# Phase A re-ordered, one LayerNorm root behind the attention's last exponential, sixteen first experts in one run, and GpSimd's zeros behind a scatter

## The chip, the cores and the metric

The kernel runs on one core of a Trainium2 chip. The metric is the device time of one execution in microseconds (us). Five engines work beside each other and wait for one another by semaphores: TensorE (PE: matrix products and transposes into PSUM), VectorE (DVE), ScalarE (ACT: activation functions, each from a function table that has to be loaded), GpSimd (POOL) and SyncE (SP, which issues transfers). Each engine takes its own instructions in the order in which they are written.

## The reference

The input x has 32 sequences of 256 rows of 128 values, 8192 rows in all. Six sub-layers follow one another, each on the LayerNorm of x:

```
x = x_in
x = x + 0.5 * quant_ffn(LN(x))      # rows quantised to int8 by their largest value, one 128x128 product
x = x + edges_attn(LN(x))           # see below
x = x + 0.5 * quant_ffn(LN(x))      # the same weights again
x = x + 0.5 * moe(LN(x))            # 8 experts, each row to its top 2, 256 rows each, in groups of 1024 rows
x = x + local_attn(LN(x))           # 16 heads over pieces of the sequence
x = x + 0.5 * moe(LN(x))

def quant_ffn(l):                   # q() rounds to int8
    return q(l) @ q(rhs) * scale(l) * scale(rhs)

def edges_attn(d):
    enc   = nystrom(d)[0] + d       # a landmark attention, of sequence 0 alone, added to every sequence
    data  = (enc[0] @ wq) @ (enc[0] @ wk).T / sqrt(32)
    alpha = softmax(segment_sum(adj_vals * data[adj_rows, adj_cols], adj_rows))   # over 256 rows
    xl    = alpha[:, None] * (d @ wv_w + wv_b)
    sw    = sigmoid(-xl) ** 2
    return xl * 2 * sw + 2 * enc * (1 - sw)
```

An expert computes `(gelu(t @ w0) * (t @ w1)) @ wo` with 688 hidden values.

## The kernel before

x stays in SBUF the whole time as a tile X of 128 partitions by 64 tiles of 128 values. The 64 tiles make eight groups of eight tiles (1024 rows each); a group is also a group of the mixture of experts.

**Phase A** (about 29 to 262 us) does the first quantised layer, the LayerNorm after it and the adjacency matrix. For each group the functions first_pe, first_dve, first_act and a POOL part issue the same steps in an order that is written out by hand. DVE quantises the normalised rows xq (lines L413 to L417; POOL rounds them, L446), PE turns them (L455), DVE copies the turned rows (L425), PE multiplies them in two halves of four tiles (L465, "product 0" and "product 1"), DVE scales each half (L431) and adds to X (L438), then takes the sums of the next LayerNorm (L332 to L342). ACT takes the root (L356), DVE the reciprocal (L346), ACT writes the normalised rows xn (L362). From xn of the group before, PE makes landmark means (L489) that DVE copies (L483). Beside this run 16 "edge columns" per group: a column is 128 edges; for it two one-hot tiles are made, by DVE (L1717, L1719) or, for the columns in the list TAKEN, by ACT (L1730 a square, L1734 a ReLU), and PE multiplies them into the adjacency matrix in four passes (L1446). Behind some columns PE multiplies zeros (L1441, counted by the table LULL). Early steps of the landmark attention ("early") and, in the last group, convolution bands ("bands", L1357, L1359) are on PE too. Both products of a group go through one PSUM bank (`side`), so product 1 waits until DVE has scaled product 0 (semaphore q_half).

**Phase B** (to about 376 us) ends the landmark attention and the edges' softmax.

**Rounds.** From then on the program is a row of rounds R = -2, -1, 0, 1, ..., 10 (FIRST = -2; -1 and 0 are called FILL). In round R, group R+2 gets the edges' layer ("e") and the second quantised layer ("q"), group R the first experts ("m0"), group R-1 the local attention, group R-2 the second experts ("m1"). A steady round takes about 232 us: the attention, then the eight m1 experts, then the eight m0 experts. Each expert has three slots, one for each pair of hidden blocks; slot i is 3 times the expert plus the pair. In a slot PE multiplies (L908, L911), ACT takes the gelu (L837, L839), DVE multiplies the two halves (L795, L797, "hid"); at the end of an expert PE multiplies the hidden rows back (L876), and its result is turned (L886), copied (L815, L819) and stored to memory (YE). The work of the other layers is put into these slots by tables: `b.put((18, qq[0]), ...)` issues part qq[0] in slot 18, before that slot's own instruction of the engine. "root" below is the square root of a LayerNorm on ACT; it needs another function table than the exponential or the gelu, so two table loads of ACT go with it.

Each run of experts drains at its end (the last two results are turned, copied and stored with nothing beside them). Rounds -1 and 0 each have a run of eight m0 experts, with the e, q and routing work of groups 1 to 3 in their slots. In round 0 POOL gathers the experts' results of group 0 ("c0", L743), after which DVE adds them to X.

In round -2 POOL fills sixteen halves of the attention's operand tiles with zeros (L2342, L2343) and then the ones (L2347 to L2350), before the edges' work of group 0.

## Time and profile before

| what | value |
|---|---|
| median of 3 runs | 2450.24 us (2449.69 to 2452.5) |
| the profiled execution | 2459.05 us, of it 2457.2 us the span |
| mean granted TensorE clock in it | 0.932 of full speed |
| busy: PE, DVE, ACT, POOL | 82%, 57%, 49%, 26% of the span |
| the chain that ended last: PE, DVE, ACT | 53%, 21%, 13% of the span |

The span is the stretch from the first to the last instruction of the profiled execution; the little around it is in the execution's own time. The chain is followed back from the last instruction: PE's share says how much of the span would follow PE directly.

### The profile page before, as it was taken

The page shows a single profiled execution, that of the slowest core. Times are in us where ns is not written, and L with a number is a line of the kernel's source. Part 1 is how long each engine was busy: PE and PEld are TensorE (multiplying, and loading weights), DVE is VectorE, ACT ScalarE, POOL GpSimd, SP SyncE. Part 2 cuts the span into 40 slices and gives each one's busy share as a digit, 9 for nine tenths or more (in the row PEclk, how much of TensorE's full clock was granted, in tenths as well). Part 3 has the DMA queues.
Part 4 walks back from the last instruction along what each step waited for, and adds up shares of the span by engine and source line. Part 5 has one row for each costly group of instructions (what it writes and reads, how often), then busy time and mean ns, then how long its engine had stood idle before and what let it go on. Part 6 is the DMA issues. An engine that isn't in the chain of part 4 may idle for free.

```text
span 2457.2 us, 38274 instructions
## 1 busy us (share of the span) xinstructions
PE 2027.2 (82%) x13466; PEld 1601.4 (65%) x13466; DVE 1398.3 (57%) x3917; ACT 1204.0 (49%) x2574; POOL 647.6 (26%) x664
## 2 busy tenths in 40 slices
PE   3877872588788788998899899989998999789884
PEld 2666552476557556876787678667866876666763
DVE  4776626453556675566656665756584365355522
ACT  3665313444446456555645654665464546245421
POOL 3111003323130133234223332332243133022052
PEclk9899875799899999999999999999999999899987
DMA  7100000112211322322132213223222312312121
GB/s 237 50 1 1 2 0 0 32 43 63 59 46 43 74 53 62 86 56 57 57 92 63 67 50 80 70 57 72 65 63 65 90 52 65 84 41 56 37 64 47
DMA packets 228943, 141.24 MB, mean 57 GB/s; under 512 B 116489, under 2 KB 206732, under 8 KB 228754
## 3 DMA queue, kind: packets, MB, share of 16 engines
q1 hardware_dynamic: 174320, 85.60, 14.3%
q0 software_dynamic: 16960, 34.74, 4.9%
q10 hardware_dynamic: 37474, 18.46, 2.7%
q8 instruction: 109, 1.79, 0.3%
q14 instruction: 80, 0.66, 0.1%
HBM read 82.48 MB, written 57.16 MB: 57 GB/s over the span
## 4 chain that ended last, share of the span: by engine, by line
PE 53%; DVE 21%; ACT 13%; issue 6%; DMA 4%; POOL 2%; SPq 2%; ACTq 0%; POOLq 0%; DVEq 0%
PE PS L908 15%; PE PS L876 9%; PE PS L1207 4%; PE PS L1170 3%; PE PS L1188 3%; PE PS L1193 3%; DVE AR L1085 2%; ACT AR L362 2%; PE PS L1446 2%; ACT AR L1141 2%; DVE xnT L1269 2%; DVE small L332 2%; DVE AR L795 2%; PE PS L911 2%; ACT xn L362 1%
## 5 line engine op out<-in xcount | busy, mean ns | idle before, releaser
L908 PE MATMUL PS<-AR,W 128*128 128x256 f32 x2560 | 637.6, 396 | 31.4 <-DVE AR L795 16.2
L795 DVE TENSOR_TENSOR AR<-AR,PS 128x512 f32<-128x512 f32 (+1 forms) x384 | 228.6, 597 | 616.4 <-ACT AR L837 496.2
L908 PEld LDWEIGHTS PS<-AR,W 128*128 128x128 f32 x2560 | 486.5, 199 | 99.7 <-DVE AR L797 18.5
L837 ACT ACTIVATE AR<-PS 128x512 f32<-128x512 f32 (+1 forms) x384 | 200.9, 525 | 540.4 <-PE PS L908 415.2
L1141 ACT ACTIVATE AR<-PS 128x512 f32<-128x512 f32 x512 | 303.6, 600 | 227.8 <-PE PS L1193 222.4
L1085 DVE TENSOR_REDUCE AR<-PS 128x2 f32<-128x512 f32 x512 | 335.1, 688 | 134.1 <-PE PS L1170 130.1
L876 PE MATMUL PS<-AR,WO 128*128 128x256 f32 (+1 forms) x1536 | 356.9, 382 | 0.0
L876 PEld LDWEIGHTS PS<-AR,WO 128*128 128x128 f32 (+1 forms) x1536 | 295.0, 193 | 42.5
L1170 PE MATMUL PS<-AR 128*128 128x256 bf16 x1024 | 202.4, 284 | 42.1 <-DVE AR L1085 26.0
L743 POOL DMA_INDIRECT AR<-YE,gidx1c x128 | 129.0, 1008 | 381.8 <-issue 278.8
L743 POOL DMA_INDIRECT AR<-YE,gidx x128 | 128.6, 1005 | 346.8 <-ACT AR L1141 303.3
L1188 PE MATMUL PS<-AR 128*128 128x256 bf16 x1024 | 202.5, 280 | 13.6 <-ACT AR L1141 11.4
L1193 PE MATMUL PS<-AR,pick 128*128 128x256 bf16 x1024 | 198.6, 276 | 0.0
L726 POOL DMA_INDIRECT XE<-AR,sidx x128 | 130.8, 1022 | 256.3 <-DVE AR L795 128.3
L726 POOL DMA_INDIRECT XE<-xn,sidx x128 | 125.5, 981 | 211.5 <-ACT AR L1141 119.7
L1446 PE MATMUL PS<-AR 128*128 128x256 f32 x512 | 135.8, 416 | 52.1 <-ACT AR L1734 51.9
L1170 PEld LDWEIGHTS PS<-AR 128*128 128x128 bf16 x1024 | 99.2, 118 | 102.0 <-DVE AR L1085 51.8
L1446 PEld LDWEIGHTS PS<-AR 128*128 128x128 f32 x512 | 102.2, 208 | 74.6 <-DVE AR L1719 27.1
L1207 PE MATMUL PS<-AR 128*32 128x256 f32 x2048 | 140.0, 392 | 8.1 <-ACT AR L1141 8.1
L1188 PEld LDWEIGHTS PS<-AR 128*128 128x128 bf16 x1024 | 102.6, 117 | 49.8 <-ACT AR L1141 43.0
L362 ACT ACTIVATE AR<-X,small 128x128 f32<-128x128 f32 x248 | 102.4, 489 | 18.3 <-DVE small L347 17.5
L1193 PEld LDWEIGHTS PS<-AR,pick 128*128 128x128 bf16 x1024 | 101.7, 99 | 7.4
(357 smaller groups left out, 2717.7 us busy)
## 6 DMA issues: line engine op xcount, KB each, us to landing
AR<-XE SPq DMA_DIRECT2D x128, 128.0 KB, 2.2
YE<-AR ACTq DMA_DIRECT2D x128, 128.0 KB
AR<-QD SPq DMA_DIRECT2D x384, 32.0 KB
QD<-AR SPq DMA_DIRECT2D x8, 768.0 KB, 5.2
AR<-KD SPq DMA_DIRECT2D x64, 96.0 KB
W<-in_L_ffn_w_kernel_dram SPq DMA_DIRECT2D x2, 2560.0 KB, 13.4
OD<-AR SPq DMA_DIRECT2D x128, 36.0 KB
X<-in_L_attn_dense_dram SPq DMA_DIRECT2D x8, 512.0 KB, 4.2
```

The costliest lines, as they stand in the source:

```text
L726: pool.indirect_dma_start(rows_of(p, g), bass.IndirectOffsetOnAxis(ap=sidx[tab][:, k, t:t + 1], axis=0), rows[:, t, :], None, bounds_check ...
L743: pool.indirect_dma_start(yg[:, k, t, :], None, results_of(p, g), bass.IndirectOffsetOnAxis(ap=at[:, k, t:t + 1], axis=0), bounds_check=E ...
L795: ins = dve.tensor_tensor(hf[:, cols], gl[i % 2][:, cols], H[:, 2 * (i % 2) + 1, cols], ALU.mult)
L876: mm = pe.matmul(Y[:, 0, 0:CAP], WO[rows, e, b, :], hid[e % 2][rows, b, :], start=(b == 0), stop=(b == HBLK - 1))
L908: mm = pe.matmul(H[:, b0, b * CAP:(b + 1) * CAP], w0[:, e, hb * P:(hb + 1) * P], xeT[e % 2], start=True, stop=True)
L1085: dve.tensor_reduce(mx[c % 2][:, :, b], score_bank(c, b).rearrange("p (h q) -> p h q", h=2), AX.X, ALU.max).then_inc(S["a_mx"], 1)
L1141: act.activation(EX[:, li, :], H[:, 2 + i % 2, :], ACT.Exp, scale=A_SCALE).then_inc(S["a_ex"], 1)
L1170: mm = pe.matmul(score_bank(c, b)[:, h * 256:(h + 1) * 256], keys(c, P, h, b), queries(c, b), start=True, stop=True)
L1188: pe.matmul(o[:, h * 256:(h + 1) * 256], keys(c, P, h, b), queries(c, b), start=(h == 0), stop=False, skip_group_check=True)
L1193: mm = pe.matmul(o.rearrange("p (h q t) -> p q h t", h=2, q=2)[:, q], pick[:, q * PB + b:q * PB + b + 1].broadcast_to([P, P]), MP[c % 2].r ...
L1207: mm = pe.matmul(Y[32 * j:32 * j + 32, 0, r * 256:(r + 1) * 256], VA[c % 2][:, 4 * r + j, h, :], EX[:, 4 * r + j, h * 256:(h + 1) * 256], ...
L1446: mm = pe.matmul(H[:, u, 0:SEQ], ER[:, q, u * P:(u + 1) * P], EV[:, q, :], start=False, stop=False)
```

## The change

Four edits stand in one diff.

1. Phase A: product 1 goes to another PSUM bank, so the two products of a group follow each other without q_half. DVE's one-hot tiles, the copies and the scaling are put in another order, so are PE's columns, ACT makes its squares one column ahead in three buffers, the early steps on ACT come before its columns 2 to 7, and eight zero products per group are left instead of fourteen.
2. Rounds 1 to 5: the sums of the edges' LayerNorm (for group R+2) move into the attention's slots 58 and 61, its root behind the last exponential. The parts of the second quantised layer each move one slot later on DVE and ACT (on PE they stay).
3. Rounds -1 and 0: their sixteen experts are one run without a drain between.
4. POOL: the sixteen zero fills move from round -2 to behind the scatters of round -1, with a semaphore of their own (a_zero).

In DVE's order in a steady group of phase A of the kernel before, L346/L347 are the reciprocal for the rows xq, L483 the landmark copy, L1717/L1719 one-hot tiles, L425 the copy of the turned rows, L431 the scaling, L438 the addition:

```order
L483 COPY AR<-PS 128x128 [waits lm_mm]
L1719 TENSOR_SCALAR AR<-AR 128x256 [waits ed_mm]
L1717 TENSOR_SCALAR AR<-AR 128x256 [waits ed_mm]
L425 TENSOR_SCALAR xnT<-PS 128x1024 [waits q_tr]
L1719 TENSOR_SCALAR AR<-AR 128x256 [waits ed_mm]
L431 SCALAR_TENSOR_TENSOR tmp<-PS,small,RS 128x128 [waits q_mm]
L431 SCALAR_TENSOR_TENSOR tmp<-PS,small,RS 128x128 x3
L1719 TENSOR_SCALAR AR<-AR 128x256 [waits q_ch,ed_mm]
L431 SCALAR_TENSOR_TENSOR tmp<-PS,small,RS 128x128 [waits q_mm]
L431 SCALAR_TENSOR_TENSOR tmp<-PS,small,RS 128x128 x3
L438 TENSOR_TENSOR X<-X,tmp 128x1024 [waits q_ch]
```

The same place in the changed kernel, where the lines have moved by three to five (L487, L428, L434 and L442 are L483, L425, L431 and L438 of before):

```order
L487 COPY AR<-PS 128x128 [waits lm_mm]
L428 TENSOR_SCALAR xnT<-PS 128x1024 [waits q_tr]
L1724 TENSOR_SCALAR AR<-AR 128x256 [waits ed_mm]
L1722 TENSOR_SCALAR AR<-AR 128x256 [waits ed_mm]
L1724 TENSOR_SCALAR AR<-AR 128x256
L1724 TENSOR_SCALAR AR<-AR 128x256 [waits ed_mm]
L434 SCALAR_TENSOR_TENSOR tmp<-PS,small,RS 128x128 [waits q_mm]
L434 SCALAR_TENSOR_TENSOR tmp<-PS,small,RS 128x128 x3
L434 SCALAR_TENSOR_TENSOR tmp<-PS,small,RS 128x128 [waits q_mm]
L434 SCALAR_TENSOR_TENSOR tmp<-PS,small,RS 128x128 x3
L442 TENSOR_TENSOR X<-X,tmp 128x1024 [waits q_ch]
```

The copy of the turned rows now stands directly behind the landmark copy, and the two scalings follow each other with no one-hot tile between.

In DVE's order in the m1 experts of a steady round before, L413 to L421 quantise the rows of the second quantised layer, L795 is hid of a slot, L981 to L983 belong to the local attention's front:

```order
L795 TENSOR_TENSOR AR<-AR,PS 128x256 [waits m_gl]
L797 TENSOR_TENSOR AR<-AR,PS 48x256
L413 TENSOR_REDUCE small<-AR 128x8 [waits ln_xn]
L417 TENSOR_SCALAR AR<-AR,small 128x128 x7
L421 TENSOR_SCALAR AR<-AR 128x1024 [waits q_t]
L795 TENSOR_TENSOR AR<-AR,PS 128x512 [waits m_gl]
L981 TENSOR_TENSOR xn<-tmp,AR 128x1024 [waits a_hi]
L982 CAST AR<-xn 128x8x128 [waits a_ch]
L983 TENSOR_TENSOR AR<-xn,AR 128x8x128 [waits a_ch]
L795 TENSOR_TENSOR AR<-AR,PS 128x512 [waits m_gl]
L425 TENSOR_SCALAR AR<-PS 128x1024 [waits q_tr]
```

The same place in the changed kernel:

```order
L799 TENSOR_TENSOR AR<-AR,PS 128x256 [waits m_gl]
L801 TENSOR_TENSOR AR<-AR,PS 48x256
L799 TENSOR_TENSOR AR<-AR,PS 128x512 [waits m_gl]
L416 TENSOR_REDUCE small<-AR 128x8 [waits ln_xn]
L420 TENSOR_SCALAR AR<-AR,small 128x128 x7
L424 TENSOR_SCALAR AR<-AR 128x1024 [waits q_t]
L985 TENSOR_TENSOR xn<-tmp,AR 128x1024 [waits a_hi]
L986 CAST AR<-xn 128x8x128 [waits a_ch]
L987 TENSOR_TENSOR AR<-xn,AR 128x8x128 [waits a_ch]
L799 TENSOR_TENSOR AR<-AR,PS 128x512 [waits m_gl]
L801 TENSOR_TENSOR AR<-AR,PS 48x256
L428 TENSOR_SCALAR AR<-PS 128x1024 [waits q_tr]
```

The quantising has moved behind the hid of slot 18 and now runs straight into the attention's front; the copy of the turned rows has moved behind the hid of slot 20.

In ACT's order at the end of the attention before, L1141 is the exponential, L1126 the copy of the attention's output, L837 a gelu, L356 the root:

```order
L1141 ACTIVATE AR<-PS 128x512 [waits a_slot]
L1126 COPY AR<-PS 128x16x16 [waits a_pv]
L812 COPY AR<-PS 128x256 [waits m_xt,a_od0]
L837 ACT_TABLE_LOAD [waits m_hid]
L837 ACTIVATE AR<-PS 128x512 [waits m_h]
L812 COPY AR<-PS 128x256
L356 ACT_TABLE_LOAD
```

The same place in the changed kernel:

```order
L1145 ACTIVATE AR<-PS 128x512 [waits a_slot]
L356 ACT_TABLE_LOAD
L356 ACTIVATE small<-small,epsc 128x8 [waits ln_var]
L1130 COPY AR<-PS 128x16x16 [waits a_pv]
L816 COPY AR<-PS 128x256 [waits m_xt,a_od0]
L841 ACT_TABLE_LOAD [waits m_hid]
L841 ACTIVATE AR<-PS 128x512 [waits m_h]
L816 COPY AR<-PS 128x256
```

The root with its table load stands between the last exponential and the output's copy, and the gelu's table is loaded once behind it.

The diff, cut to its core:

```diff
+        def product_bank(where, h):
+            return PS[:, 0, :] if where is FIRST_Q and h == 1 else where[1]
...
-                ch.wait()
+                if h == 1 or where is ROUND_Q:
+                    ch.wait()
...
                 if h == 0:
                     pe.wait_ge(S["q_qT"], n + 1)
-                else:
+                elif where is ROUND_Q:
                     pe.wait_ge(S["q_half"], n + 1)
...
+            beside(NS)
             if n is not None:
                 out(NC - 1, 3)
...
-        LULL = {1: 2, 2: 2, 8: 6, 10: 4}
+        LULL = {2: 2, 8: 4, 10: 2}
...
         def edges_act(act, g, lo, hi):
-            for j in range(lo, hi):
-                if j not in TAKEN:
-                    continue
...
+            for j in mine[:1]:
+                square(j)
+            for j, follows in zip(mine, mine[1:] + [None]):
+                n = ones_made(g, j)
+                if follows is not None:
+                    square(follows)
                 act.wait_ge(S["ed_mm"], EG * g + j + 1)
                 act.wait_ge(S["ed_sq"], n)
...
         def round_dve, one(R):
+                if R.i == 0:
+                    return
...
-                    b.put(*zip((12, 13, 39, 46), started.pop()))
+                    b.put(*zip((12, 13, 46, 46), started.pop()))
...
+                if R.i > 0 and R.has(2):
+                    le = ln_dve(dve, L_MAIN + R.norm("e", 2), R.g(2))
+                    b.put((58, le[0]), (61, le[1]))
                 attend_dve(dve, n, ch, b)
-                if R.i in FILL:
-                    experts_dve(dve, R.after().heavy("m0", 0), fill(R))
+                if R.i == -1:
+                    for N in (R, R.after()):
+                        experts_dve(dve, N.after().heavy("m0", 0), fill(N))
                     return
...
-                          (13, lq_[0]), (14, lq_[1]), (15, lq_[2]), (18, qq[0]), (20, qq[1]), (21, qq[2]), (22, qq[3]))
+                          (13, lq_[0]), (14, lq_[1]), (17, lq_[2]), (19, qq[0]), (21, qq[1]), (22, qq[2]), (23, qq[3]))
...
         def round_act, one(R):
+                if R.i > 0 and R.has(2):
+                    le = ln_act(act, L_MAIN + R.norm("e", 2), R.g(2), xn2)
+                    b.put((NS, le[0]))
...
-                        b.put((1, le[0]), *zip((3, 3, 4, 4), le[1:]), (5, te[0]), (6, te[1]))
+                        b.put(*zip((3, 3, 4, 4), le[1:]), (5, te[0]), (6, te[1]))
...
-                    b.put((10, ee[0]), (11, ee[1]), (11, ee[2]), (15, lq_[0]),
-                          (16, lambda: act.wait_ge(S["e_fin"], ge + 1)), *zip((16, 16, 17, 17), lq_[1:]))
+                    b.put((10, ee[0]), (11, ee[1]), (11, ee[2]), (16, lq_[0]),
+                          (17, lambda: act.wait_ge(S["e_fin"], ge + 1)), *zip((17, 17, 18, 18), lq_[1:]))
...
         def round_pe, one(R):
-                if R.i in FILL:
-                    experts_pe(pe, [(0, R.after().heavy("m0", 0), fill(R))], R.g(1))
+                if R.i == -1:
+                    experts_pe(pe, [(0, N.after().heavy("m0", 0), fill(N)) for N in (R, R.after())], run_of(R))
                     return
...
             def operands():
-                pool.wait_ge(S["alpha"], 1)
                 for k in range(DEPTH):
                     for tile in (KA[k].rearrange("p g t -> p (g t)"), QA[k]):
                         f = tile.bitcast(F32)
-                        ch.link(pool.memset(f[32:64, :], 0.0))
-                        ch.link(pool.memset(f[64:P, :], 0.0))
+                        zeros.link(pool.memset(f[32:64, :], 0.0))
+                        zeros.link(pool.memset(f[64:P, :], 0.0))
...
         def round_pool, one(R):
                 if R.i == FIRST:
-                    operands()
                     rest()
...
+                    if R.i == -1:
+                        operands()
...
                     if R.i == 0:
-                        sp.wait_ge(S["a_ones"], ONES)
+                        sp.wait_ge(S["a_zero"], ZEROS)
...
         def first_act(g):
+                early_act(act, g)
                 edges_act(act, g, 2, 8)
-                early_act(act, g)
...
         def first_dve(g):
-                edges_dve(dve, g, 2, 6)
                 qq[1]()
-                edges_dve(dve, g, 6, 7)
+                edges_dve(dve, g, 2, 5)
                 qq[2]()
-                edges_dve(dve, g, 7, 8)
                 qq[3]()
                 hold(dve, S["x_done"], g + 1)
                 l2[0]()
                 l2[1]()
-                edges_dve(dve, g, 8, 10)
+                edges_dve(dve, g, 5, 7)
                 l2[2]()
-                edges_dve(dve, g, 10, 16)
+                edges_dve(dve, g, 7, 16)
...
         def first_pe(g):
-                edges_pe(pe, g, 0, 1)
                 if EARLY.get(g) == "turn":
                     early_pe(pe, g)
                 if not isinstance(g, int) or g > 0:
                     lm_pe(pe, g - 1)
-                edges_pe(pe, g, 1, 3)
+                edges_pe(pe, g, 0, 1)
                 qq[0]()
+                edges_pe(pe, g, 1, 2)
                 qq[1]()
+                qq[2]()
                 if EARLY.get(g) != "turn":
                     early_pe(pe, g)
-                edges_pe(pe, g, 3, 5)
+                edges_pe(pe, g, 2, 5)
                 if isinstance(g, int) and g == NG - 1:
                     bands_pe(pe)
-                qq[2]()
                 edges_pe(pe, g, 5, 16)
```

## Rows read from the trace of the kernel before

**Rows 1.** The page's busy time of each engine.
```profile
PE 2027.2 (82%) x13466; PEld 1601.4 (65%) x13466; DVE 1398.3 (57%) x3917; ACT 1204.0 (49%) x2574; POOL 647.6 (26%) x664
```
**Rows 2.** Windows: start:end, length; busy time (instructions) per engine; PE clock, DMA.
```profile
139.26:167.34 28.08, 22.35 (x114) 17.57 (x114) 20.36 (x75) 17.05 (x39) 3.62 (x1) 0.94 0.00 1
222.23:254.97 32.74, 27.93 (x142) 22.87 (x142) 19.00 (x64) 13.70 (x32) 3.88 (x1) 0.90 0.00 1
931.00:1005.00 74.00, 65.81 (x337) 55.47 (x337) 48.09 (x109) 45.77 (x95) 20.82 (x20) 0.98 0.19 52
```
**Rows 3.** Timeline, ACT: start, length, line [idle before <- releaser]: phase A's first xn rows.
```profile
55.57 3.19 ACT L362 ACTIVATE xn<-X,small 128x128 f32<-128x128 f32 x8
```
**Rows 4.** Timeline, DVE, a steady group of phase A; the last row the last group.
```profile
144.17 1.66 DVE L417 TENSOR_SCALAR tmp<-AR,small 128x128 f32<-128x128 f32 x8
...
156.14 0.69 DVE L425 TENSOR_SCALAR xnT<-PS 128x1024 bf16<-128x1024 bf16 x1 [1.57 <-PE PS L455]
...
161.05 1.13 DVE L431 SCALAR_TENSOR_TENSOR tmp<-PS,small,RS 128x128 f32<-128x128 f32 x4 [2.03 <-PE PS L465]
...
247.53 1.13 DVE L431 SCALAR_TENSOR_TENSOR tmp<-PS,small,RS 128x128 f32<-128x128 f32 x4 [7.46 <-PE PS L465]
```
**Rows 5.** Timeline, PE, the same steady group.
```profile
139.40 3.42 PE L1446 MATMUL PS<-AR 128*128 128x256 f32 x8 [3.36 <-ACT AR L1734]
142.65 0.60 PE L1441 MATMUL PS<-AR 128*128 128x256 bf16 x4
...
158.89 1.89 PE L1446 MATMUL PS<-AR 128*128 128x256 f32 x8
```
**Rows 6.** Timeline, DVE, group 0's second quantised layer in round -2.
```profile
391.12 3.96 DVE L417 TENSOR_SCALAR AR<-AR,small 128x128 f32<-128x128 f32 x8
...
398.76 0.68 DVE L425 TENSOR_SCALAR AR<-PS 128x1024 bf16<-128x1024 bf16 x1
```
**Rows 7.** Timeline, POOL: first of the sixteen zero fills, and behind round -1's scatters.
```profile
382.86 0.94 POOL L2342 MEMSET AR<- 32x1024 f32 x1 [0.16 <-POOL small L1695]
...
482.82 2.49 POOL L587 TENSOR_TENSOR AR<-AR,xg 128x512 f32<-128x512 f32 x2 [30.41 <-PE PS L557]
```
**Rows 8.** Timeline, PE, across the seam of the two first runs.
```profile
541.36 2.75 PE L876 MATMUL PS<-AR,WO 128*128 128x256 f32 x12
...
562.91 3.62 PE L908 MATMUL PS<-AR,W 128*128 128x256 f32 x16
...
570.70 3.62 PE L908 MATMUL PS<-AR,W 128*128 128x256 f32 x16
580.77 0.66 PE L886 MATMUL PS<-ident,AR 128*128 128x128 f32 x2 [6.45 <-ACT AR L815]
```
**Rows 9.** Timeline, POOL, the first of group 0's sixteen gathers.
```profile
551.70 1.05 POOL L743 DMA_INDIRECT AR<-YE,gidx  x1 [25.79 <-DMA YE<-AR]
```
**Rows 10.** Timeline, ACT, the first m1 slots of round 3.
```profile
934.90 1.28 ACT L356 ACT_TABLE_LOAD   x1
```
**Rows 11.** Timeline, PE, m1 slots of round 3.
```profile
940.01 5.38 PE L908 MATMUL PS<-AR,W 128*128 128x256 f32 x16 [2.78 <-DVE AR L795]
...
987.81 0.41 PE L886 MATMUL PS<-ident,AR 128*128 128x128 f32 x2 [1.79 <-ACT AR L815]
...
996.98 0.62 PE L455 MATMUL PS<-identb,AR 128*128 128x128 bf16 x8
...
1004.21 0.39 PE L465 MATMUL PS<-qrhs,AR 128*128 128x128 bf16 x4
```
**Rows 12.** Timeline, ACT, the gelu of slot 18 there.
```profile
994.96 0.60 ACT L837 ACTIVATE AR<-PS 128x512 f32<-128x512 f32 x1 [0.94 <-PE PS L908]
```
**Rows 13.** Timeline, DVE, the quantising of round 3 and what follows.
```profile
992.84 1.22 DVE L413 TENSOR_REDUCE small<-AR 128x8 f32<-128x1024 f32 x1
...
996.96 0.69 DVE L795 TENSOR_TENSOR AR<-AR,PS 128x512 f32<-128x512 f32 x1
...
1000.68 0.68 DVE L795 TENSOR_TENSOR AR<-AR,PS 128x512 f32<-128x512 f32 x1
```

More of the change, by code:

```diff
@@ L251, in build @@
         EV = ar.take((DEEP, SEQ))
-        apart = [ar.take((SEQ,)) for _ in range(2)]
+        apart = [ar.take((SEQ,)) for _ in range(3)]
         zrow = ar.take((SEQ,), BF16)
@@ L464, in product @@
                     u = h * HT + t
-                    mm = pe.matmul(side[:, t * P:(t + 1) * P], qT[:, u * P:(u + 1) * P], qrhs[:, :],
+                    mm = pe.matmul(product_bank(where, h)[:, t * P:(t + 1) * P], qT[:, u * P:(u + 1) * P], qrhs[:, :],
                                    start=True, stop=True)
@@ L1722, in edges_act, with square @@
         def edges_act(act, g, lo, hi):
-            for j in range(lo, hi):
-                if j not in TAKEN:
-                    continue
-                q, n = j % DEEP, ones_made(g, j)
-                if n > 2:
-                    act.wait_ge(S["ed_a"], n - 2)
-                act.activation(apart[n % 2], iota, ACT.Square,
-                               bias=nerf[:, bass.ds(EG * g + j, 1)]).then_inc(S["ed_sq"], 1)
+            mine = [j for j in range(lo, hi) if j in TAKEN]
+            def square(j):
+                n = ones_made(g, j)
+                if n > 3:
+                    act.wait_ge(S["ed_a"], n - 3)
+                act.activation(apart[n % 3], iota, ACT.Square,
+                               bias=nerf[:, bass.ds(EG * g + j, 1)]).then_inc(S["ed_sq"], 1)
+            for j in mine[:1]:
+                square(j)
+            for j, follows in zip(mine, mine[1:] + [None]):
+                n = ones_made(g, j)
+                if follows is not None:
+                    square(follows)
                 act.wait_ge(S["ed_mm"], EG * g + j + 1)
                 act.wait_ge(S["ed_sq"], n)
-                act.activation(ER[:, q, :], apart[n % 2], ACT.Relu, bias=one_c[:, 0:1],
+                act.activation(ER[:, j % DEEP, :], apart[n % 3], ACT.Relu, bias=one_c[:, 0:1],
                                scale=-1.0).then_inc(S["ed_a"], 1)
@@ L2326, in one @@
                 N = R.after()
-                experts_pe(pe, [(1, R.heavy("m1", -2), b), (0, N.heavy("m0", 0), heavy(N))], R.g(1))
+                experts_pe(pe, [(1, R.heavy("m1", -2), b), (0, N.heavy("m0", 0), heavy(N))], run_of(R))
             rounds(pe, one)
-        ONES = 4 * DEPTH + 2 * 4
+        ONES = 2 * 4
+        ZEROS = 4 * DEPTH
         def ones_pool(pool):
             ch = Chain(pool, S["a_ones"], 0)
+            zeros = Chain(pool, S["a_zero"], 0)
             def operands():
-                pool.wait_ge(S["alpha"], 1)
                 for k in range(DEPTH):
@@ L2355, in round_pool @@
         def round_pool(pool):
+            operands, rest = ones_pool(pool)
             def one(R):
@@ L2388, in one @@
                 if R.i == FIRST:
-                    operands, rest = ones_pool(pool)
-                    operands()
                     rest()
```

34 lines of the change are left out of this document (21 added, 13 removed).

## The prediction, made before the changed kernel was run

> **What bounds the kernel now.** I read the page's busy times first: PE is busy 82% of the span, so most of what follows is about what PE waits for [rows 1]. Then I cut windows at places that the four edits touch [rows 2]. In a steady group of phase A (139.26 to 167.34, from one start of the xn rows to the next) PE is busy 22.35 of 28.08 us and DVE 20.36: neither is the bound, they wait for each other. In the m1 experts of round 3 (931 to 1005) PE is busy 65.81 of 74: it is the bound, and a late piece in a slot shows as a wait of PE. Then I read the timelines inside these windows, for DVE and PE in phase A [rows 4, 5], for the start of the rounds [rows 6, 7], for the seam of the two first runs [rows 8, 9] and for the m1 slots [rows 10 to 13].
>
> **Phase A.** The seven intervals between the first xn rows (55.57) and the last (254.97) take 199.4 us [rows 2, 3]. In a steady one DVE stands still for 28.08 - 20.36 = 7.7 us; two of the waits are 1.57 us for the turn ahead of L425 and 2.03 us ahead of L431, where product 1 came behind edge columns that PE had been given first [rows 4]. The new order puts L425 directly behind the landmark copy and the products next to each other, so these two go, and so does most of the wait for the landmarks, which no longer follow column 0. What is late next is PE: its work is 22.35, less six zero products of 0.15 us (0.60 for four), so 21.4 [rows 2, 5]. To that I add one gap of 2 us, of the size of the waits just named: ACT's one-hot tiles for columns 2 and 4 now stand behind its early copy, which waits for PE's early product. So a period of 23.5 us, and 7 x 23.5 = 164.5, which is 34.9 less. The first group gains one difference of periods, 28.08 - 23.5 = 4.6. In the last group the wait of 7.46 us behind the bands leaves DVE's chain [rows 4], and that gain is already in the seventh period; but PE still does the bands, now between columns 4 and 5, so its columns end later behind the last xn rows: I take 5.4 of the 7.46 back, the rest lying in PE's own idle time. Phase A: -34.9 - 4.6 + 5.4 = -34. Written out for a period p this is 8p - 222, so the bounds are -43 (p = 22.4, PE's work and 1 us) and -18 (p = 25.5, a third of DVE's 7.7 us gone).
>
> **The start of the rounds.** While POOL fills zeros (from 382.86, sixteen fills), the eight scalings L417 take 3.96 us against 1.66 in phase A [rows 4, 6, 7]; that is 2.3, and the short operations around it about 1 more by the same ratio. With the fills gone the quantising ends some 3.3 us earlier, and the sums of the next LayerNorm no longer stand between it and L425 at 398.76, about 1.6 more. This is on the chain to group 0's routing: -5, bounds -3 and -6. The fills lie behind round -1's scatters, where POOL was idle for 30.41 us [rows 7], and their readers come in round 0, so their own 16 us cost nothing on POOL. What they do to DVE there is bounded from the same rows: nothing, or 0.58 of 16 us if hid slowed like L417; since PE is the bound there I take 0, and up to +5.
>
> The row shows 3.96 us for work that takes 1.66 with POOL quiet. The Trainium skill (GPSIMD Engine Reference, Key points) says that GpSimd contends with VectorE where VectorE runs in a two-port mode or reads two tensors from SBUF. Hid reads one operand from PSUM, so by that rule the fills cost nothing beside the experts and the sum below stays at -6; by the row's ratio carried over to hid, with DVE as the bound, it would be -1.
>
> **Sixteen experts in one run.** PE no longer drains and refills at the seam. But the gather of group 0 waits for all eight stores of the first run: it starts at 551.70, released by the last store, 7.6 us behind PE's product at 541.36 + 2.75 = 544.1 [rows 8, 9]. In one run an expert's result is stored two experts later, and an expert takes 7.8 us there (562.91 to 570.70) [rows 8]. So the eighth store is issued 15.6 us behind 544.1, and with 2 us for it to land the gather starts near 562: +10. That gather is waited for already: at 580.77 PE has stood 6.45 us for L815, which on ACT is behind the root of the LayerNorm that needs the combined rows [rows 8]. This piece keeps its slot, so its end moves by the full 10; PE, there earlier by the drain, only waits longer. Value +10, bounds +5 and +11.
>
> **The edges' root.** In slot 1 of the m1 run ACT loads the root's table (1.28 us), takes the root and loads the gelu's again, and PE waits 2.78 us for the hid behind it [rows 10, 11]. Behind the last exponential one of the loads is saved and the other lies mostly in ACT's wait for the last output; I leave 0.4 there. So -2.4 in each of rounds 1 to 5; bounds -2.8 and 0 (if the edges' transfers end later than that anyhow).
>
> **The second quantised layer, one slot later on DVE and ACT but not on PE.** Round 3 as the example, in times of before. The quantising began at 992.84, behind the hid of slot 17, ended at 996.96, and PE's turn in slot 20 came at 996.98 without a wait; product 1 was issued at 1004.21 [rows 11, 13]. Now it comes behind the hid of slot 18. The gelu of slot 18 stood at 994.96 [rows 12], and has four xn rows in front that had been a slot earlier: 1.6 us, half of the 3.19 of eight [rows 3]. So gelu to 997.2, hid to 997.9, quantising (4.1) to 1002.0, and the turn at 1002, where PE had arrived by 996.98: a wait of up to 5. Then DVE runs straight on into the attention's front (from 997.65 to 1000.68 before: 3.0) and only then does the hid of slots 19 and 20, each some 0.7 to 0.8, and L425: 1007.4; product 0 follows. Product 1, in slot 22, waits for the scaling behind the hid of slot 21, and that for the gelu of PE's own slot 21: slot (1.9), gelu (0.6), hid (0.7), four scalings (1.13 [rows 4]) make 1012.2. That is 8.0 behind 1004.21. The root, one slot later, frees PE of the 1.79 us at 987.81 [rows 11], which is within this reckoning, since ACT and not PE sets gelu 18. I give back 1 for shorter waits behind it: +7 in each of rounds 1 to 5, bounds 0 (PE finds other work ready) and +8. What would hide it is a PE that could go on past the waiting turn; in program order the gelu of slot 20 and its own products stand behind it.
>
> **Sum.** -34 - 5 + 10 + 5 x (7 - 2.4) = -34 - 5 + 10 + 23 = -6. On the profiled execution, 2459.05, that is 2453; its time lies 8.8 above the median 2450.24, and I carry the same difference over: 2444.
>
> **Rivals.**
> *The late slots cost nothing.* If ACT's rows and DVE's hid come early enough for PE's slot 20, the 7 us vanish and only the -2.4 stays: -34 - 5 + 10 - 12 = -41, 2409. For it: DVE is busy only 48.09 of 74 us in that window and ACT 45.77 [rows 2]. Against it: the quantising ended 0.02 us ahead of the turn already, so one slot has no cover. Chance 0.23.
>
> *Phase A stays on PE at the lower clock, and the rounds' losses win: slower than before.* Eight passes, two columns, take 3.42 us behind a wait of 3.36, and 1.89 in a stretch without one [rows 5], so a column at the lower level costs 0.77 more; the granted clock was 0.94 in that group, 0.90 in the last [rows 2]. If columns 2 to 7 all wait for ACT's tiles behind the early copy, PE has its long wait there, runs the columns behind it at 1.2 GHz, and the period only falls to 25.5; with the late slots at their full 8: -18 - 5 + 10 + 5 x (8 - 2.4) = +15, 2465. By the forecast's other terms (-5, +10, +23, so +28) it decides from the period at which phase A gives less than 28: 222 - 8p = 28, p = 24.3. For it: fourteen zero products become eight, and PE's work and the period leave one another little room. Against it: the long waits of before go with the old order. Chance 0.27.
>
> The rows show both levels of TensorE in one group, the lower behind an idle stretch. The Trainium skill (TensorE: Matmul & The Clock Gate, Part 1) says that the gate's default is the lower level and that activity releases it; by that rule fewer zeros in the gaps speak for the second rival (2465) and a denser period for the forecast (2444).
>
> *The seam doesn't matter.* If the gather's end is covered, the +10 goes: -16, 2434. Against it stands the 6.45 us that PE already waits. This lies within the forecast's own range and has 0.08 of its chance.
>
> **How the numbers follow.** Chances: the forecast 0.50 (its own range 2432 to 2456), first rival 0.23, second 0.27. The range for 8 in 10 goes from 2405 to 2468, which the bounds of phase A (25 us apart) and of the late slots (five times 8) ask for. A measurement here can tell about 0.2%, 4.9 us, from no change: between 2445.3 and 2455.1. The first rival is faster in all of its part, the forecast in about half of its (0.26), and no change in 0.16 and slower in 0.08 of it; the second is slower in 0.22 and unchanged in 0.05. So faster 0.49, same 0.21, slower 0.30.
>
> **What would show it.** In the changed profile: xn rows every 23 to 24 us in phase A and phase B starting near 232 instead of 266; eight scalings of 1.7 us in round -2; the first gather near 523 (552 less 39 for phase A and the start, plus 10); no wait for a hid in slot 1 of the m1 run; a wait of PE of 2 us or more at the turn L459 and at product 1 (L469) in rounds 1 to 5. The forecast is wrong if phase A's period is 25 or more, or if L459 and L469 show no wait in the rounds.

## The result: 0.27% slower

The changed kernel takes 2454.86 us (median of 18 runs, 2443.54 to 2460.44), the one before 2447.86 in the same sessions (18 runs, 2437.64 to 2452.5). The ratio is 1.0027, 95% interval 1.0016 to 1.0038: 6.6 us slower, where 6 us faster had been forecast.

Single executions of either kernel lie up to some 10 us from the median, and the two profiled ones happen to lie on opposite sides: the one before 11 above its median (2459.05), the changed one 7 below (2447.86). So the two spans differ by 11 us the wrong way round. Parts are therefore read from the traces at points that match, and priced by the ratios of timed runs. One execution among all those below, of 7022.61 us, is left out of every figure.

The page of the changed kernel, the busy time of each engine, which answers to [rows 1], and the span:

```profile
span 2446.1 us, 38170 instructions
...
PE 2014.9 (82%) x13418; PEld 1595.4 (65%) x13418; DVE 1392.1 (57%) x3917; ACT 1190.8 (49%) x2569; POOL 646.8 (26%) x664
```

Windows of the changed kernel (start:end, length, busy time of each engine, granted clock): two steady groups and the last group of phase A, cut like [rows 2] at starts of the xn rows, and the rest to the end of phase A:

```profile
123.13:146.57 23.44, 21.17 (x113) 17.07 (x112) 20.18 (x75) 16.19 (x39) 3.62 (x1) 0.97 0.00 1
146.57:169.06 22.49, 20.23 (x117) 17.19 (x116) 20.26 (x75) 16.20 (x40) 6.57 (x2) 0.92 0.01 1
192.30:218.80 26.50, 26.50 (x138) 21.92 (x138) 19.93 (x67) 13.25 (x32) 3.88 (x1) 0.89 0.00 1
218.80:230.42 11.62, 11.62 (x64) 10.17 (x63) 1.50 (x4) 6.36 (x17) 0.00 (x0) 0.95 0.01 2
```

A steady group fell from 28.08 to about 23; the first xn rows start at 51.62 instead of 55.57 [rows 3], the last at 218.80 instead of 254.97, so the seven intervals take 167.2 instead of 199.4, 23.9 each. PE and DVE are both busy over 85% of a group now.

The group that [rows 10] to [rows 13] call round 3 is round 2: the turns of rounds 2 and 3 of the kernel before start at 996.98 and 1229.02. Round 3 shows the same there, 1.79 us of wait at L886 and none at the turn and at product 1:

```profile
1219.84 0.41 PE L886 MATMUL PS<-ident,AR 128*128 128x128 f32 x2 [1.79 <-ACT AR L815]
...
1229.02 0.62 PE L455 MATMUL PS<-identb,AR 128*128 128x128 bf16 x8
...
1236.24 0.39 PE L465 MATMUL PS<-qrhs,AR 128*128 128x128 bf16 x4
1236.47 1.95 PE L908 MATMUL PS<-AR,W 128*128 128x256 f32 x8
```

The timeline of PE in the m1 experts of round 3 of the changed kernel:

```profile
1201.28 0.41 PE L871 MATMUL PS<-ident,AR 128*128 128x128 f32 x2 [1.99 <-ACT AR L823]
...
1205.48 0.41 PE L890 MATMUL PS<-ident,AR 128*128 128x128 f32 x2 [0.34 <-ACT AR L819]
1209.62 0.84 PE L459 MATMUL PS<-identb,AR 128*128 128x128 bf16 x8 [3.72 <-DVE AR L424]
1210.25 2.02 PE L912 MATMUL PS<-AR,W 128*128 128x256 f32 x4
1212.07 1.06 PE L915 MATMUL PS<-AR,WT 128*112 128x256 f32 x2
...
1216.15 1.89 PE L912 MATMUL PS<-AR,W 128*128 128x256 f32 x8
1220.55 0.61 PE L469 MATMUL PS<-qrhs,AR 128*128 128x128 bf16 x4 [2.51 <-DVEq L439]
1220.95 3.22 PE L912 MATMUL PS<-AR,W 128*128 128x256 f32 x8
...
1224.23 1.03 PE L912 MATMUL PS<-AR,W 128*128 128x256 f32 x4
1225.09 0.59 PE L915 MATMUL PS<-AR,WT 128*112 128x256 f32 x2
```

The turn (L459) waits 3.72 us and product 1 (L469) 2.51; a wait at both was forecast. Two things were not in the reckoning. PE also waits 1.99 us at L871, for the copy of a store (L823) that stands behind the xn rows on ACT; that takes up the 1.79 us at L886 of before, of which 0.34 are left. And the passes right behind the two long waits take longer: four of L912 2.02 us against 1.03 a little later, two of L915 1.06 against 0.59, eight of L912 3.22 against 1.89. Behind product 1 that is not so in every round: with the same wait of 2.51 us, the eight passes take 3.45 and 3.22 us in rounds 2 and 3, and 1.95 in rounds 4 and 5.

The same stretch, from a product of the edges' layer (L577, L581) to the first passes of the seventh expert, in windows of the kernel before and then of the changed one:

```profile
1195.80:1242.58 46.78, 44.60 (x232) 38.06 (x233) 31.23 (x74) 26.27 (x57) 11.33 (x11) 1.00 0.22 55
```
```profile
1172.07:1228.34 56.27, 47.71 (x233) 40.28 (x233) 29.85 (x68) 26.27 (x57) 11.26 (x11) 0.94 0.25 55
```

It takes 9.5 us longer. PE's idle time grows from 2.2 to 8.6, which is 6.4; its busy time grows by 3.1 for the same instructions, with the granted clock at 0.94 instead of 1.00. In rounds 2, 4 and 5 of the same execution the stretch takes 56.50, 54.87 and 54.73 us.

Between the two traces the changed kernel is ahead by 36.2 us at the last xn rows, 46.2 at the first scatter of POOL (384.79 against 430.99), 37.9 at the first gather (513.81 against 551.70), and then gives it back: at the first exponential of the attention in rounds 3, 4 and 5 it is ahead by 21.4 (1064.98 against 1086.35), 14.2 and 8.4. Not all of the 46.2 comes from the edits: 5.4 are won in phase B, which none of them touches. From the end of phase A to the quantising of group 0 it takes 116.87 us at a granted clock of 0.83 in the changed kernel's trace and 122.22 at 0.79 in the trace of before; but the run with 64 products below, which is the changed kernel up to there, takes 121.09 at 0.80.

### The profile page after: what moved, and what is told of

It is laid out like the page before. It is cut to its first block, busy times and chain, and to the rows that moved or that the text cites. A ratio compares the mean times of both kernels' runs of the same rounds, so it can differ in the third digit from the quotient of the medians.

```text
span 2446.1 us, 38170 instructions
## 1 busy us (share of the span) xinstructions
PE 2014.9 (82%) x13418; PEld 1595.4 (65%) x13418; DVE 1392.1 (57%) x3917; ACT 1190.8 (49%) x2569; POOL 646.8 (26%) x664
## 4 chain that ended last, share of the span: by engine, by line
PE 44%; DVE 10%; ACT 8%; issue 3%; DMA 2%; SPq 2%; POOL 1%; ACTq 0%; POOLq 0%; DVEq 0%
PE PS L912 15%; PE PS L880 9%; PE PS L1212 3%; PE PS L1175 3%; PE PS L1193 3%; PE PS L1198 2%; DVE AR L1089 2%; DVE xnT L1274 2%; ACT AR L1145 2%; PE PS L915 2%; PE PS L1160 1%; ACT AR L362 1%; ACT AR L841 1%; PE PS L679 1%; PE PS L890 1%
## 5 line engine op out<-in xcount | busy, mean ns | idle before, releaser
L912 PE MATMUL PS<-AR,W 128*128 128x256 f32 x2560 | 635.2, 395 | 21.2 <-DVE AR L801 19.6
L799 DVE TENSOR_TENSOR AR<-AR,PS 128x512 f32<-128x512 f32 (+1 forms) x384 | 229.1, 597 | 652.4 <-ACT AR L841 521.7
L912 PEld LDWEIGHTS PS<-AR,W 128*128 128x128 f32 x2560 | 483.3, 198 | 87.0 <-DVE AR L801 24.4
L880 PE MATMUL PS<-AR,WO 128*128 128x256 f32 (+1 forms) x1536 | 358.7, 384 | 0.0
L880 PEld LDWEIGHTS PS<-AR,WO 128*128 128x128 f32 (+1 forms) x1536 | 297.0, 194 | 43.7
L1198 PE MATMUL PS<-AR,pick 128*128 128x256 bf16 x1024 | 199.4, 277 | 0.0
L1451 PE MATMUL PS<-AR 128*128 128x256 f32 x512 | 131.9, 411 | 35.3 <-ACT AR L1746 25.5
```

Of the source, the lines that this page charges most:

```text
L799: ins = dve.tensor_tensor(hf[:, cols], gl[i % 2][:, cols], H[:, 2 * (i % 2) + 1, cols], ALU.mult)
L880: mm = pe.matmul(Y[:, 0, 0:CAP], WO[rows, e, b, :], hid[e % 2][rows, b, :], start=(b == 0), stop=(b == HBLK - 1))
L912: mm = pe.matmul(H[:, b0, b * CAP:(b + 1) * CAP], w0[:, e, hb * P:(hb + 1) * P], xeT[e % 2], start=True, stop=True)
L1198: mm = pe.matmul(o.rearrange("p (h q t) -> p q h t", h=2, q=2)[:, q], pick[:, q * PB + b:q * PB + b + 1].broadcast_to([P, P]), MP[c % 2].r ...
L1451: mm = pe.matmul(H[:, u, 0:SEQ], ER[:, q, u * P:(u + 1) * P], EV[:, q, :], start=False, stop=False)
```

## The experiments

Each is timed against the kernel before, with the ratio's 95% interval; differences from the changed kernel are those of the ratios (1.0027), times 2450.

**The late slots undone.** DVE's and ACT's parts back where they were, all else as changed:

```diff
-(17, lq_[2]), (19, qq[0]), (21, qq[1]), (22, qq[2]), (23, qq[3])    # DVE
+(15, lq_[2]), (18, qq[0]), (20, qq[1]), (21, qq[2]), (22, qq[3])
-(16, lq_[0]), (17, e_fin), *zip((17, 17, 18, 18), lq_[1:])          # ACT
+(15, lq_[0]), (16, e_fin), *zip((16, 16, 17, 17), lq_[1:])
```

> The changed kernel with the second quantised layer's parts back in their old slots (DVE 15, 18, 20, 21, 22; ACT 15 to 17), all else as changed. Theory 1 (the late slots make PE wait at the turn and at product 1, some 7 us in each of rounds 1 to 5): 30 to 35 us faster than the changed kernel, so about 2420 (28 below the kernel before), and no wait of 2 us at the turn or at product 1 in the rounds. Theory 2 (the late slots are hidden, the loss is a lower TensorE clock in phase A): within 4 us of the changed kernel, about 2455.

2405.13 us, ratio 0.9834 (0.9819 to 0.9849): 47 us faster than the changed kernel, with an uncertainty of 5. The first theory holds and was too small. In its trace the turn and product 1 have no wait, and the passes behind them take what they took before.

**Phase A as before**, the rest changed (the diff's hunks of phase A taken back).

> The changed kernel with phase A as before (order, banks, buffers, fourteen zero products). Theory 1 (phase A gives 36 us, as the trace shows): about 36 slower than the changed kernel, 2491. Theory 2 (fewer zero products cost clock in most executions, so that phase A gives only half): 15 to 20 slower, 2473.

2490.44, ratio 1.0175 (1.0158 to 1.0192): 36 us slower than the changed kernel, with an uncertainty of 5, so the new order gives 36, as in the trace.

**Two runs of eight again** (the hunks on the sixteen experts taken back).

> The changed kernel with the sixteen first experts in two runs of eight again. Theory 1 (the eighth store, two experts later, holds up group 0's gather): about 8 us faster than the changed kernel, 2447, the first gather starting some 8 us earlier. Theory 2 (the gather is covered, the saved drain counts): about 2 us slower, 2457.

2441.88, ratio 0.9977 (0.9965 to 0.9989): 12 us faster than the changed kernel, with an uncertainty of 4. The timelines show POOL's first gather; first the changed kernel, then this one:

```profile
513.81 1.05 POOL L747 DMA_INDIRECT AR<-YE,gidx  x1 [33.96 <-DMA YE<-AR]
```
```profile
505.72 1.05 POOL L747 DMA_INDIRECT AR<-YE,gidx  x1 [24.42 <-DMA YE<-AR]
```

8.1 us later in one run, or 9.6 counted from the first scatter, which comes at 384.79 and 386.32. PE's wait behind it, in the changed kernel:

```profile
527.59 3.48 PE L912 MATMUL PS<-AR,W 128*128 128x256 f32 x8 [5.39 <-DVE AR L801]
542.63 0.66 PE L890 MATMUL PS<-ident,AR 128*128 128x128 f32 x2 [11.57 <-ACT AR L819]
```

The 6.45 us of [rows 8] have become 5.39 and 11.57: the one run takes PE to this place earlier, and there it waits for the same rows, which come later.

**The zero fills back in round -2.**

> The changed kernel with GpSimd's sixteen zero fills back in round -2. Theory 1 (they slow the eight scalings of group 0 from 1.7 to 4.0 us on the chain): about 4 us slower than the changed kernel, 2459. Theory 2 (a wait for another engine takes the scalings' place, or the fills cost as much where they now lie): within 2 us, 2455.

2456.33 (median of five), ratio 1.0042 (1.0025 to 1.0059): 4 us slower, with an uncertainty of 5, so the timed runs don't tell the theories apart. The traces show the first. DVE's eight scalings of group 0, first in the changed kernel, then with the early fills:

```profile
349.52 1.66 DVE L420 TENSOR_SCALAR AR<-AR,small 128x128 f32<-128x128 f32 x8
```
```profile
357.45 3.96 DVE L420 TENSOR_SCALAR AR<-AR,small 128x128 f32<-128x128 f32 x8
```

From the start of the quantising to group 0's first edge product it takes 11.00 us with the late fills and 14.67 with the early ones.

**The late slots alone**, on the kernel before.

> The kernel before with only the second quantised layer's parts one slot later on DVE and ACT. Theory 1 (PE meets the turn and product 1 too early by itself, about 10 us in each of rounds 1 to 5, of which some 3 are passes at the lower clock behind the waits): about 50 slower than the kernel before, 2498. Theory 2 (the parts came late only because the other edits had brought PE forward): at most 20 slower, 2468.

2494.7, ratio 1.0196 (1.0171 to 1.0221): 48 us slower by itself, with an uncertainty of 6. So it is not the other edits that make the slots late. The stretch of above, in its window:

```profile
1214.88:1271.96 57.08, 48.53 (x232) 40.91 (x233) 29.84 (x68) 26.27 (x57) 11.27 (x11) 0.91 0.26 57
```

10.3 us longer than before: 6.4 of idle time, 3.9 of the same passes at a granted clock of 0.91. In this trace it is so in each of rounds 2 to 5 (57.04 to 57.23 us).

**The edges' root alone**, on the kernel before.

> The kernel before with only the edges' root behind the last exponential (and its sums in the attention). Theory 1 (one wait of 2.8 us less in each of rounds 1 to 5): 12 to 14 faster than the kernel before, 2435. Theory 2 (the edges' transfers end later than the wait anyhow): within 4 us, 2448.

2441.1, ratio 0.9979 (0.9959 to 0.9999): 5 us faster, with an uncertainty of 5; not the 12 of the forecast. PE's waits in the m1 slots of round 3:

```profile
1164.20 0.66 PE L557 MATMUL PS<-ident,AR 128*128 128x128 f32 x4 [0.81 <-ACT AR L362]
...
1170.23 1.16 PE L1297 MATMUL PS<-wuT,tmp 128*128 128x128 f32 x8 [1.49 <-DVE tmp L1272]
```

The wait for the hid (2.78 us in [rows 11], 2.85 in round 3) is gone, but PE now waits 0.81 us for the edges' rows and 1.49 for the attention's tail, neither of which it waited for before; and the copy ahead of the first expert comes 0.3 later. Round 2 of the same execution goes otherwise. The windows run from the attention's last products to the edges' product that waits for DVE (L577), first round 3 of the kernel before, then rounds 2 and 3 of this run:

```profile
1161.26:1195.80 34.54, 27.97 (x148) 22.76 (x148) 22.34 (x50) 22.16 (x44) 11.77 (x12) 0.95 0.26 70
```
```profile
921.98:953.86 31.88, 26.66 (x149) 21.47 (x149) 20.91 (x41) 20.71 (x43) 11.75 (x12) 1.00 0.27 76
1151.34:1186.13 34.79, 28.34 (x148) 22.62 (x148) 20.91 (x41) 20.83 (x43) 12.23 (x12) 0.95 0.28 71
```

Before, it takes 34.49 to 34.54 us in rounds 2 to 4. Where the granted clock is now 1.00, the stretch is 2.2 to 2.7 us shorter, about the forecast's 2.4; where it is 0.95, it is no shorter. Rounds 4 and 5 of this run are like its round 3 (34.80 and 35.08 us). In the changed kernel's trace it is the other way round: 34.91 in round 2, 32.11 to 32.31 in rounds 3 to 5. What decides it isn't shown.

**PE one slot later too.** The changed kernel with `b.put((21, qq[0]), (22, qq[1]), (23, qq[2]))` on PE.

> The changed kernel with PE's turn and its two products one slot later too (21, 22, 23), so that DVE is again two slots ahead of the turn. Theory 1 (what counts is the distance between DVE's and PE's slots): no wait at the turn nor at product 1, about as fast as with the old slots, 2405, or some 5 less since the wait for L819 behind the root is gone too. Theory 2 (slots 16 to 19 are too full for ACT and DVE wherever PE stands): still 20 or more slower than with the old slots, 2425 or more.

2434.32, ratio 0.995 (0.9929 to 0.9971): 19 faster than the changed kernel, 28 slower than with the old slots, each with an uncertainty of 6. The second theory's time; of the first, the waits at the turn and at product 1 are gone in round 3, but others stand in the place itself. PE's waits in round 3:

```profile
1190.20 0.41 PE L871 MATMUL PS<-ident,AR 128*128 128x128 f32 x2 [1.98 <-ACT AR L823]
1194.40 0.41 PE L890 MATMUL PS<-ident,AR 128*128 128x128 f32 x2 [0.34 <-ACT AR L819]
1202.35 3.46 PE L912 MATMUL PS<-AR,W 128*128 128x256 f32 x8 [2.96 <-DVE AR L799]
```

The last is the hid of slot 19, which now stands behind the quantising and the attention's front in one piece on DVE. In the changed kernel the quantising lay under the wait for the turn, and the front beside the passes behind it.

**ACT's slots back, DVE late** (but for DVE's reciprocal, which goes back to slot 15 with them).

> The changed kernel with only ACT's slots of the second quantised layer's LayerNorm back (15 to 17, DVE's reciprocal in 15); its quantising and scaling on DVE stay late. Theory 1 (two places are to blame: ACT's rows in slots 17 and 18 delay a store's copy and a gelu, some 2 us; DVE's quantising straight ahead of the attention's front delays the turn and product 1, the rest): waits of 2.0 and 0.3 us at L871 and L890 gone, the 1.8 us at L890 back, the turn's wait about 2; 10 to 15 faster than the changed kernel, 2442. Theory 2 (the rows' place is the whole cause): as fast as with all slots back, 2405.

2452.39, ratio 1.0017 (0.9998 to 1.0035): 2.5 us faster than the changed kernel, with an uncertainty of 5, so neither theory's number. ACT's late rows are not the main cause: the 1.99 us at L871 go, the 1.79 us at L890 come back, and the turn still waits (3.46 us in round 3, not the 2 expected).

**The quantising back in slot 18 as well**, only the copy and the scalings late (DVE 15, 18, 21, 22, 23; ACT old).

> The changed kernel with ACT's slots back (15 to 17), DVE's reciprocal in 15 and its quantising in 18, only the copy of the turned rows and the two scalings on DVE late (21, 22, 23). Theory 1 (the quantising behind the hid of slot 18, straight ahead of the attention's front, costs the turn's wait and its slow passes, 5 to 6 us a round; the late scaling costs the wait at product 1 and its slow passes, about 4): no wait at the turn, 2.5 us at product 1; 25 to 30 faster than the changed kernel, 2428. Theory 2 (product 1's wait follows from the late turn alone): as fast as with all slots back, 2405.

2430.88, ratio 0.9926 (0.99 to 0.9952): 25 us faster than the changed kernel, with an uncertainty of 7. In round 3:

```profile
1198.00 0.62 PE L459 MATMUL PS<-identb,AR 128*128 128x128 bf16 x8
...
1203.92 0.40 PE L469 MATMUL PS<-qrhs,AR 128*128 128x128 bf16 x4 [1.06 <-DVE AR L428]
...
1208.78 0.45 PE L469 MATMUL PS<-qrhs,AR 128*128 128x128 bf16 x4 [2.50 <-DVEq L439]
```

The turn has no wait; the late copy and scalings cost 1.06 and 2.50 us of their own, so the first theory holds. So the 47 us split into about 22 for the quantising's slot (against the run before it), 23 for the copy and the scalings (against all slots back), each with an uncertainty of 7 to 8, and little for ACT's.

**Is it the clock, behind the waits?** The changed kernel with PE kept busy ahead of the turn, by products of a bf16 tile whose result the turn overwrites:

```diff
+def kept_warm(R=R):
+    pe.wait_ge(S["x_done"], NG + R.update("e", 2) + 1)
+    for _ in range(28):
+        pe.matmul(SIDE2[:, 0:P], identb[:, :], identb[:, :], start=True, stop=True)
+if ge > 0:
+    b.put((20, kept_warm))
```

> The changed kernel with 28 multiplications of a 128x128 bf16 tile, whose result the turn overwrites, on PE right ahead of the turn in rounds 1 to 5, where it waits 3.7 us. They fit in the wait. Theory 1 (the passes behind the turn run at the lower clock because PE stood still ahead of them, some 2 us in each round): 8 to 10 faster than the changed kernel, 2446, and the passes behind the turn at their full speed. Theory 2 (the wait alone costs, the clock falls for the other waits anyhow): within 3 us of it or slower, 2455.

2456.84, ratio 1.0033 (1.0017 to 1.0049): no gain (1.5 us slower, with an uncertainty of 5), but not decisive. The 28 took only 1.73 us, and PE still stood idle for 2.17 ahead of the turn. The same with 64:

> The changed kernel with 64 instead of 28 multiplications of a 128x128 bf16 tile ahead of the turn in rounds 1 to 5: at the 0.062 us that each took in the run with 28 (1.73 us), 3.9 us, the whole of the wait ahead of the turn. Theory 1 (the passes behind the turn are slow because PE stood still ahead of it): the 12 passes of L880 behind it take 2.75 instead of 3 to 4 us, the pair of L915 0.59 instead of 1.06, and the kernel is 8 to 10 us faster than the changed one, 2446. Theory 2 (they are slow for another reason): the passes stay slow, the time within 3 us, 2455.

2445.9, ratio 0.9989 (0.9969 to 1.0009): 9 us faster than the changed kernel, with an uncertainty of 6. In the trace, PE with 28 and then with 64:

```profile
1209.04 1.73 PE L2342 MATMUL PS<-identb 128*128 128x128 bf16 x28
1212.93 0.62 PE L459 MATMUL PS<-identb,AR 128*128 128x128 bf16 x8 [2.17 <-DVE AR L424]
...
1215.18 4.00 PE L880 MATMUL PS<-AR,WO 128*128 128x256 f32 x12
```
```profile
1209.79 3.74 PE L2342 MATMUL PS<-identb 128*128 128x128 bf16 x64
1213.68 0.62 PE L459 MATMUL PS<-identb,AR 128*128 128x128 bf16 x8 [0.15 <-DVE AR L424]
...
1215.48 2.76 PE L880 MATMUL PS<-AR,WO 128*128 128x256 f32 x12
```

The turn comes no earlier: its wait of 3.72 us is now 3.74 of products and 0.15 of wait. Yet the twelve passes of L880 behind it take 2.76 instead of 4.00. Windows from the turn to product 0 in round 3, of the changed kernel, with 28 and with 64:

```profile
1209.62:1215.70 6.08, 6.08 (x26) 5.05 (x27) 5.13 (x7) 1.13 (x3) 2.66 (x3) 0.72 0.07 21
```
```profile
1212.93:1219.02 6.09, 6.09 (x27) 4.98 (x28) 5.04 (x7) 1.13 (x3) 2.67 (x3) 0.72 0.08 23
```
```profile
1213.68:1218.89 5.21, 4.56 (x27) 3.72 (x27) 5.04 (x7) 1.13 (x3) 1.79 (x2) 1.00 0.09 27
```

So the slow passes at the turn come from PE standing still ahead of it. They cost 1.5 us of PE's time, of which 0.87 are won back: product 0 now waits 0.65 us for the copy of the turned rows. The stretch takes 5.21 us in each of rounds 2 to 5. Five times 0.87 makes some 4 us, which lies within the uncertainty of the timed 9. The passes behind product 1 stay slow, since its wait stays.

**The best of it.** Phase A, the zero fills and the edges' root of the change, with the old slots and two runs of eight:

> The changed kernel without the one run of sixteen experts and with the second quantised layer's parts in their old slots: phase A, the edges' root and the zero fills of the change alone. Theory 1 (the parts add): 2405 less 12 is 2393, 2.2% below the kernel before. Theory 2 (with the slots back the gather's delay is taken up by a later wait): about 2403.

2400.64, ratio 0.9813 (0.9789 to 0.9837), nearer to the second theory. Once more, with the next run beside it:

> The version with phase A, the zero fills and the edges' root of the change, two runs of eight and the old slots, once more beside the last one, for a narrower interval: 2400, about 1.9% below the kernel before; a saving of 8 us against the same version with one run of sixteen (2405), as the traces show at the first gather, or none.

2404.59, ratio 0.981 (0.9785 to 0.9836). Against the version with one run of sixteen (0.9834) that is 5 to 6 us, with an uncertainty of 7. That is not clear of zero, as the 12 found on the changed kernel are, though its first gather, too, starts at 506.4 instead of 515.7. And without the root:

> The kernel before with phase A and the zero fills of the change alone (the edges' root and the second quantised layer in their old places, two runs of eight). Theory 1 (the root behind the last exponential gives nothing: the wait of 2.85 us it takes away comes back at the edges' turn and behind it): within 4 us of the version with the root moved, about 2401. Theory 2 (it gives the 12 us of the prediction): 2412.

2406.55, ratio 0.9828 (0.9801 to 0.9855): 4 us slower than with it, with an uncertainty of 8. It agrees with the 5 found alone, and tells neither of its theories from the other. So phase A is the one edit whose gain is clear of the uncertainty; the fills and the root, 4 to 5 us each, are not. With the three of them the kernel is 1.9% below the one before.

## Why the prediction was wrong, step by step

| step | forecast | timed runs | trace |
|---|---|---|---|
| phase A | -34 | -36 ± 5 | -35.8 (its end at 230.42 instead of 266.25) |
| start of the rounds | -5 | -4 ± 5 (the fills alone) | -4.5 (from group 0's quantising to its first edge product 11.00 instead of 15.46) |
| sixteen in one run | +10 | +12 ± 4 (on the changed kernel), +5 ± 7 (with the old slots) | +9.6 (first scatter to first gather, 129.02 instead of 119.40) |
| edges' root | -12 | -5 ± 5 | -2.7 to +0.5 in a round, by the granted clock |
| late slots | +35 | +47 ± 5 undone, +48 ± 6 alone | +8.0 to +9.7 in rounds 2 to 5, alone +10.3 to +10.5 |
| sum | -6 | +6.6 measured; the steps above add up to +14 | |

The plus and minus come from the intervals of the two ratios compared. The steps sum to 7 us more than was measured for the whole, within what five such uncertainties leave open, so no step of its own is read into it. The late order also holds in round -2, where it saves 1.0 us (with the old slots 12.04 instead of 11.00 in the second row); the prediction has it in its -5, as the sums that no longer stand ahead of L425.

*Phase A was right in size, though its parts missed and made each other good.* The seven intervals give 32.2 us instead of 34.9 (the period is 23.9 where 23.5 was forecast), the first group 4.0 instead of 4.6. The prediction then took 5.4 back for columns that end later behind the last xn rows; that end takes 11.6 us, and took 11.3 before. The bands lie in the last interval instead, in which PE is busy for the whole of its 26.50 us. That the sum is within 2 us is luck in this part. The gap that was put in by estimate is there: PE waits 2.26 us at 143.03 for an ACT one-hot tile behind the early copy:

```profile
140.40 0.38 PE L1446 MATMUL PS<-AR 128*128 128x256 bf16 x2
143.03 4.18 PE L1451 MATMUL PS<-AR 128*128 128x256 f32 x17 [2.26 <-ACT AR L1746]
```

The second rival, a period of 25.5, is refuted. It had the sign right, but not through phase A; its other half, the late slots at their full 8, was still too small for the timed runs.

*The late slots are the step that failed, by size.* The mechanism stands: waits at L459 and L469 in rounds 1 to 5, 3.72 and 2.51 us in round 3. The hand schedule made product 1 8.0 us late, and it is, 48.48 us into the stretch of round 3 instead of 40.44. But that is in part luck: 6.4 of the 8.0 are idle time, and the rest are slower passes, above all behind the turn, which the schedule put at their usual length. From there the prediction gave back 1, for +7. Nothing came back by the end of the stretch; another 1.4 us went to the passes behind product 1, 3.22 us instead of 1.95. [Rows 5] had shown just this, 3.42 against 1.89 us for eight passes, and the prediction used it for phase A but not for the waits that it itself predicted in the rounds. So the term is nearly 10 in this round, and five rounds of it were timed at 47 to 48 where 35 had been forecast.

*The edges' root missed by size too.* The term of -2.4 lay near the favourable bound, and the timed 5 us in five rounds lie nearer to the other, 0. Rounds at a granted clock of 1.00 do give about 2.4, but not only by the wait: there the same passes are also faster (26.66 us instead of 27.97), and new waits, for the edges' rows and the attention's tail, take part of the gain back. At 0.95 they take back all of it; the prediction had named 0 for the edges' transfers, which is another reason.

*The seam was right in its mechanism*: the eighth store holds up the gather. The gather came at 513.81 where 523 had been named, since the lead at the first scatter was 46.2 and not 39. The rival that the seam doesn't matter is refuted on the changed kernel (12 ± 4), and left open beside the old slots. The first rival (late slots at no cost) is refuted by both runs of them.

On the zero fills the hid beside them tells which view holds. In the changed kernel DVE's L799 at 415.56 runs while POOL fills:

```profile
415.56 0.69 DVE L799 TENSOR_TENSOR AR<-AR,PS 128x512 f32<-128x512 f32 x1 [6.30 <-ACT AR L841]
```
```profile
415.47 0.95 POOL L2373 MEMSET AR<- 64x1024 f32 x1
```

0.69 us, as everywhere else [rows 13]. The Trainium skill's rule (GPSIMD Engine Reference, Key points) is that GpSimd contends with two-port modes of VectorE and with two operands from SBUF. The trace agrees with it for hid, which has one operand in PSUM and loses nothing. The scalings L417 lost 2.3 us; in which mode they run, no run here shows.

## What to carry to other kernels

A part that one engine makes and another takes has a distance in slots; moving the maker by one slot while the taker stays cost 48 us in five rounds, and moving both (28 us) is not the remedy where the new slot already holds other long work of the maker. When a wait of PE is predicted, look at the passes behind such waits in the trace, and price them at the lower level where it shows them there: here up to half the wait again, though not in every round. Time the parts of a bundled change apart: one part of this one gave 36 us and another took 48, and the sum of all was within 0.3% of the kernel before.

## What the runs showed of the hardware

Filling a wait of PE of 3.7 us with useless products made the turn behind it no earlier, but the passes from the turn to product 0 ran at a granted clock of 1.00 instead of 0.72 and took 5.21 us instead of 6.08; the kernel gained 9 us, with an uncertainty of 6. The Trainium skill (TensorE: Matmul & The Clock Gate, Part 1) says that activity releases the clock gate; the run with 64 products agrees. The one with 28, which left PE idle for 2.17 us ahead of the turn, gave nothing (6.09 us at 0.72).

The same program does not get the same clock each time. Behind the same wait of 2.51 us at product 1, the eight passes took 3.45 and 3.22 us in two rounds and 1.95 in two others of one execution. So a single round, or a single trace, can show an edit as a gain of over 2 us or as none, as the edges' root was.
